# One more full-precision product per tile in the first self-attention half's maxima

**Trace summary.** How to read it: one execution, slowest core, us unless ns; L and a number is a source line. 1 busy time by engine, 2 the same in 40 slices (tenths; PEclk the granted TensorE clock), 3 DMA queues, 4 the chain that set the end, 5 groups by cost and what they waited for, 6 DMA issues and landing times.

```text
span 817.0 us, 12634 instructions
## 1 busy us (share of the span) xinstructions
PE 738.1 (90%) x4382; PEld 422.4 (52%) x4382; DVE 615.1 (75%) x857; ACT 417.3 (51%) x743; POOL 144.4 (18%) x140
## 2 busy tenths in 40 slices
PE   4889999888999999999999999999996998998977
PEld 4756556773333333333333333333455676686767
DVE  7849897768977988988898988872376587687643
ACT  1234434340037777878777877776632434524421
POOL 6433210224430000000000004100101305014020
PEclk9899999995559999999999999999996899999989
DMA  8400002158451151506151515110310000000000
GB/s 258 155 1 1 2 1 89 74 191 229 120 128 53 54 130 34 136 24 137 33 130 51 129 52 120 50 46 12 108 43 28 0 2 27 1 3 24 2 26 26
DMA packets 25439, 55.73 MB, mean 68 GB/s; under 512 B 4114, under 2 KB 11460, under 8 KB 23860
## 3 DMA queue, kind: packets, MB, share of 16 engines
q1 hardware_dynamic: 22788, 47.62, 21.7%
q0 software_dynamic: 2608, 7.54, 3.0%
HBM read 27.42 MB, written 14.81 MB: 52 GB/s over the span
## 4 chain that ended last, share of the span: by engine, by line
PE 65%; DVE 16%; ACT 10%; issue 3%; DMA 3%; POOL 2%; SPq 1%; POOLq 0%; ACTq 0%; DVEq 0%
PE ps L931 16%; PE ps L945 16%; PE ps L651 11%; ACT probs L1795 8%; PE ps L730 5%; PE ps L911 4%; PE ps L1058 3%; DVE negmax_g L1533 3%; DVE negmax L1239 2%; DVE tmp L1269 2%; DMA x_tok<-in_x_dram 2%; POOL xT L513 2%; PE ps L732 2%; PE ps L741 1%; PE ps L707 1%
## 5 line engine op out<-in xcount | busy, mean ns | idle before, releaser
L1533 DVE TENSOR_REDUCE negmax_g<-ps 128x1 f32<-128x1024 f32 x256 | 302.7, 1219 | 45.1 <-PE ps L911 42.3
L1795 ACT ACTIVATE probs<-ps 128x512 f32<-128x512 f32 x512 | 265.6, 604 | 129.1 <-PE ps L931 76.2
L931 PE MATMUL ps<-qs,ks 50*128 50x512 f32 x510 | 193.8, 466 | 19.1 <-ACT probs L1795 13.5
L911 PE MATMUL ps<-ka,qa 48*128 48x512 f32 x448 | 184.2, 484 | 0.6 <-DVE negmax_g L1533 0.6
L931 PEld LDWEIGHTS ps<-qs,ks 50*128 50x128 f32 x510 | 84.9, 189 | 179.0 <-ACT probs L1795 146.0
L945 PE MATMUL ps<-probs,v_grp 128*32 128x512 f32 x1024 | 140.6, 622 | 0.0
L911 PEld LDWEIGHTS ps<-ka,qa 48*128 48x128 f32 x448 | 77.6, 193 | 12.3 <-DVE negmax_g L1533 5.4
L1269 DVE RECIPROCAL tmp<-ps 128x512 f32<-128x512 f32 x16 | 53.6, 3351 | 31.7 <-PE ps L744 31.7
L563 POOL DMA_DIRECT2D att_sums<-sums x16 | 8.8, 550 | 308.5 <-ACT sums L1802 308.5
L730 PE MATMUL ps<-qT,kbd 128*128 128x512 f32 x192 | 59.9, 437 | 1.6 <-ACT maxT L1702 1.5
L651 PE MATMUL ps<-xT,w 128*128 128x512 f32 x192 | 56.4, 439 | 5.3 <-POOL xT L513 3.1
(11 more groups left out here) (191 smaller groups left out, 827.3 us busy)
## 6 DMA issues: line engine op xcount, KB each, us to landing
qs<-qa SPq DMA_DIRECT2D x14, 384.0 KB, 6.2
ks<-ka SPq DMA_DIRECT2D x14, 384.0 KB, 7.2
q_parts<-parts SPq DMA_DIRECT2D x8, 512.0 KB, 3.7
k_parts<-parts SPq DMA_DIRECT2D x8, 512.0 KB, 4.9
att_sums<-sums POOLq DMA_DIRECT2D x16, 256.0 KB, 2.7
qa<-q_parts SPq DMA_DIRECT2D x28, 128.0 KB, 3.0
ka<-k_parts SPq DMA_DIRECT2D x28, 128.0 KB, 2.8
x_tok<-in_x_dram SPq DMA_DIRECT2D x4, 512.0 KB, 11.0
```

The lines of the kernel that those rows point to most:

```text
L911: mm = nc.tensor.matmul(ps[:, 4 + 2 * h + k, :], q_at[rows, slot, q * P:(q + 1) * P], k_at[rows, slot, k * CH:(k + 1) * CH], start=True, s ...
L931: nc.tensor.matmul(ps[:, score_bank(u), :], ks[b][rows, j // 2, kb * P:(kb + 1) * P], qs[b][rows, j // 2, ch * CH:(ch + 1) * CH], start=Tr ...
L1533: nc.vector.tensor_reduce(negmax_g[:, h * QT // 2 + at:h * QT // 2 + at + 1], ps[:, 4 + 2 * h:6 + 2 * h, :].rearrange("p a n -> p (a n)"), ...
L1795: nc.scalar.activation(probs[:, (s % 2) * HG + heads_of(half)[i], :], ps[:, score_bank(u), :], ACT.Exp, scale=SCALE).then_inc(sa_exp_done, 1)
```

**Timings so far.**

| what | us |
|---|---|
| time, median of 3 runs (lowest, highest) | 816.69 (809.69, 818.13) |
| the profiled execution: its time, its span | 818.64, 817.0 |
| TensorE matmul busy in the span | 738.1 (90%) |
| VectorE busy | 615.1 (75%) |
| ScalarE busy | 417.3 (51%) |
| VectorE, the reductions of line 1533, 256 of them | 302.7, 1219 ns each |
| TensorE, the maxima's products of line 911, the first half's 64 | 36.2, 683 ns each |
| TensorE, the maxima's products of line 911, the other 448 | 184.2, 484 ns each |

**Computes.**

```python
def mha(q_in, k_in, v_in, qw, qb, kw, kb, vw, vb, ow, ob):     # H = 16 heads of DH = 16
    Q = (q_in @ qw + qb).reshape(Bq, Lq, H, DH)
    K = (k_in @ kw + kb).reshape(Bq, Lk, H, DH)
    V = (v_in @ vw + vb).reshape(Bq, Lk, H, DH)
    scores = jnp.einsum('bqhd,bkhd->bhqk', Q, K) / np.sqrt(DH)
    attn = jax.nn.softmax(scores, axis=-1)
    out = jnp.einsum('bhqk,bkhd->bqhd', attn, V).reshape(Bq, Lq, D)
    return out @ ow + ob

def _L1_xcond_ref(x, u, t_emb, ...):
    xn = ada_ln(x, t_emb, ln1_g, ln1_b, aff1_w, aff1_b)
    x = x + mha(xn, xn, xn, sa_qw, sa_qb, ...)                 # self-attention: 1024 x 1024 per head
    x = x + mha(x, u, u, ca_qw, ca_qb, ...)
    ...
```

**Modification.** A product of `ident` (128 x 128, float32) with 256 columns of `x_tok` (128 rows, float32) goes into bank 3, and nothing reads it. It is issued after the two products of each tile from number 6 on in the first half, and of each of the six lead tiles of the second. Two waits for the last projections' results, which stood behind the first half's tiles, move ahead of the first such product.

```diff
+WARM_FROM = 6
...
+            def keep_warm():
+
+                nc.tensor.matmul(ps[:, 3, 0:D], ident[:], x_tok[:, 0, :], start=True, stop=True)
...
             for n in range(QT):
                 if n % (QT // SLOTS) == 0:
                     for j in range(n // TB, n // TB + 2):
                         pe.wait_ge(stack_a[j], 16 * LOADS)
                 if n >= 2:
                     pe.wait_ge(sa_max_done, n - 1)
                 for k in range(2):
                     tile_chunk(n, k, qa_first, ka_first)
-            pe.wait_ge(p2["parts_ready"][NB - 1], 4 * NC)
-            pe.wait_ge(p2["v_ready"][NB - 1], 2 * NC)
+                if n == WARM_FROM:
+                    pe.wait_ge(p2["parts_ready"][NB - 1], 4 * NC)
+                    pe.wait_ge(p2["v_ready"][NB - 1], 2 * NC)
+                if n >= WARM_FROM:
+                    keep_warm()
             for n in range(LEAD):
                 begin_tile(1, n)
                 for k in range(2):
                     tile_chunk(n, k)
+                keep_warm()
                 if n == 0:
                     turn_maxima(0)
```

**Estimate beforehand.** VectorE's reductions were taken to pace the maxima, with TensorE pacing tiles that get a product at the low clock. Plus 4.5 us for slow tiles and minus 6.4 us of gains gave about minus 2 us: 814 us, 80% range 807 to 825.

**Effect.** Slower: a run takes 4.6% more time than it did.

The kernel after takes 850.99 us (median of 4 runs, 847.54 to 854.26) against 813.91 us before (4 runs, 809.69 to 818.13): 1.0455 times as long, 95% interval 1.0396 to 1.0514. The profiled execution of after took 849.05 us and has a span of 847.3 us.

The account below looks back on a forecast made before the run.

Parts of the forecast that it names:

- TensorE's clock is 0.50 through the first half's maxima: First half's maxima: the low clock costs little, as VectorE's reductions set the pace at 1.26 us a tile.
- the added product is nearly free: At the high clock, each added product takes 0.53 us, fits into a reduction's 1.26 us and is off the path.
- The two waits that the change moves ahead: First half: the moved waits are for work VectorE does ahead of its reductions, so they cost nothing.
- The step that failed: First half from tile 6: the low clock rises after 5 slow tiles, each 0.9 us too long, plus 4.5 us.
- A term that was too small: Each added product on TensorE, with half the value products' columns: 0.97 us at the low clock, 0.53 us at the high.
- the strongest way to a slower end: One product a tile never raises the clock; all 32 tiles pay 0.9 us, about 845 us; slower by over 1%: 0.18.
- 4.4 us for three attention steps at the high clock: Attention steps behind the maxima: three are shortened by 1.46 us each, a gain of 4.4 us.
- 1 us each for the start of the stage and for VectorE's rests: Behind the maxima: the stage's start shortens by about 1 us and VectorE's small rests by 1 us.

**Why the prediction was wrong.**

The prediction was 814 us, in a range of 807 to 825 us; the measured time is 851 us.

**What held.** TensorE's clock is 0.50 through the first half's maxima, and there it costs little in the kernel before, because VectorE's reductions, 1.26 us a tile, set the pace. At the high clock the added product is nearly free: with four products put ahead of the first tile and one behind each, the clock stayed at 1.00, the 32 reductions took 41.17 us, 1.29 us each, and the kernel took 816.3 us. The two waits that the change moves ahead cost nothing: the first added product starts at 195.04 us, right behind its tile's products, and the reduction behind it is 1.07 us late like all that follow.

**The step that failed: the prediction had the low clock rise within some 12 us of added products, so that only five tiles would be slow.** The prediction took this from the attention steps, which run at the low clock for about that long and then speed up. The attention steps put other work on TensorE, and nothing in the profile of before said that one product a tile would do what they do. It did not: from tile 6 of the first half to the end of the six lead tiles of the second, 72 us, TensorE was busy for 10.00 of every 10 us and the granted clock was 0.50. All 32 products were paid at the low clock. That is the main cause of the measured 37 us: the products were begun at 195 us, some 7 us after the clock had fallen, and one behind each tile does not bring it back, so that a tile went from 1.26 us, VectorE's pace, to 2.30 us of TensorE alone. The traces count 26.0 us for the first half and 7.4 us for the lead.

The runs show that the product alone does not make the loss: it depends on whether the clock is high while the products run. With 24 products in a dense row behind tile 6, the clock rose from 0.50 to 1.00 within about 4 us, and the same one product a tile then kept it there at 1.29 us a tile: 828.4 us with 24 products more (one execution). With the products begun at tile 0, behind the 1.70 us in which TensorE waits for the first loads, the clock fell at 188 us just as without them, and the kernel took 854.7 us. With that wait filled by four more products it never fell in the traced maxima. With the wait filled and no product behind the tiles it fell at 192 us, and the kernel took 816.1 us. With the product twice as wide, from tile 6, the clock stayed at 0.50, and the kernel took 870.8 us.

The Trainium skill, "TensorE: Matmul & The Clock Gate", section "Part 1: The HAM clock gate", says that the throttled state is the default and that activity releases it. The dense row agrees: 0.50 until 198.4 us, 1.00 after. The table of that section of the Trainium skill has the high clock follow on sustained busy time. The busy time of the profile is no measure of that here: 72 us at 10.00 of 10.00 us stayed at 0.50, and the measurement decides.

**A term that was too small.** The product at the low clock was put at 0.97 us, half of the value products' time. It took 1.15 us; at the high clock 0.63 us of TensorE a tile in place of 0.53 us. The eight records of a step's value products, 0.62 us each in the mean of the kernel before, lie within 1.93 us at the low clock, so they overlap, and each loads 32 columns of weights; the added product loads 128 columns twice. That is the likely reason, and was not tested. The outcome that came, in which the clock never rises and all 32 tiles pay, was named by the prediction as the strongest way to a slower end, at 0.9 us a tile and 845 us; a slower end was given a chance of 0.18 only. At 1.04 us a tile, 2.30 less 1.26, it gives the 33 us of the traces.

**A gain that needs a clock held high, and is small even then.** The prediction counted 4.4 us for three attention steps at the high clock, and 1 us each for the start of the stage and for VectorE's rests. In the changed kernel the high clock came only after the first exponentials, as in the kernel before. Where it was held to the end of the lead, it fell to 0.50 in the first attention step, from about 239.5 to 243 us, where the scores wait for ScalarE's first exponentials; that this wait is the reason was not tested. In that trace the stretch from the first exponential to the end of the second half's maxima took 37.1 us against 40.9 us before, so 3.7 us came. But 1.3 us went back: the 32 tiles took 41.2 us against 40.4 us, as a tile with its product takes 1.29 us and not 1.26 us, and the way from there to the first exponential 7.8 us against 7.3 us. Of the 2.5 us left, 1.8 us also came with the four products alone. In the time no gain could be measured: the kernel took 1.005 times as long as before (interval 1.0003 to 1.0097).

What stays open: which property of the alternation of tile and product keeps the clock from rising. The wider product shows that doubling the product's columns is not enough. Nor do the runs separate the state of the clock itself from the spacing that goes with it: the products come 1.29 us apart at the high clock and 2.30 us apart at the low one.

**What to carry to other kernels.**

By these runs, filler work for the clock belongs where the clock is still high, the gap ahead of the stage included, or it has to come as one dense row that raises the clock first; put in at the low clock, one product behind each tile, it only added its own time, at the low clock's price. Before adding it, ask whether the stage is paced by TensorE at all: here VectorE set the pace of the tiles without the products even at the low clock, so that a clock held high through them left the time where it was, 816.3 us with the products and 816.1 us without. And ask what a unit costs at the low clock and whether the slack there takes it: 1.15 us had to go into a slack of 0.11 us, the 1.26 us of a tile less the 1.15 us of its own products.

**What was not expected of the hardware.**

The state behaves as if it had a memory: with the same product behind each tile, the clock stayed at 1.00 for 50 us (816.3 us) or at 0.50 for 72 us (851 us), according to where it stood when the products began. A clock that is 1.00 at the first product is not enough either: with the products begun at 187.07 us at full clock, it fell some 1.2 us later, behind a wait of 1.70 us, while TensorE had no gap. And a mean granted clock that is higher is no gain by itself: the profiled execution with the clock held had 0.981 and took 811.5 us, and the one with the four products alone had 0.943 and took 814.9 us, a difference that lies within the spread of either kernel's runs.
